# Both layer normalisations of a gated attention and expert block: from VectorE to ScalarE, with a shift per row

**Profile.** How to read it: one execution, slowest core, us unless ns; L and a number is a source line. 1 busy time by engine, 2 the same in 40 slices (tenths; PEclk the granted TensorE clock), 3 DMA queues, 4 the chain that set the end, 5 groups by cost and what they waited for, 6 DMA issues and landing times.

```text
span 854.4 us, 20882 instructions
## 1 busy us (share of the span) xinstructions
PE 788.2 (92%) x7117; PEld 586.3 (69%) x7118; DVE 642.4 (75%) x1372; ACT 463.8 (54%) x1535; POOL 403.8 (47%) x526
## 2 busy tenths in 40 slices
PE   5689999689999999999999999789999999999994
PEld 4356676466776776777777767667767777777773
DVE  5886899987988988988888877667687555555553
ACT  1386676455776776767767765734433333333331
POOL 2012155856636636645555553234466444444444
PEclk9799999799999999999999999999999999999998
DMA  8906711003003003003002001113467544432441
GB/s 266 326 7 208 212 36 32 1 2 102 8 2 105 6 5 104 4 18 93 2 29 83 1 15 62 33 62 77 70 127 148 107 75 73 73 63 52 71 65 19
DMA packets 58791, 60.74 MB, mean 71 GB/s; under 512 B 8913, under 2 KB 52561, under 8 KB 58705
## 3 DMA queue, kind: packets, MB, share of 16 engines
q1 hardware_dynamic: 42976, 42.19, 17.9%
q0 software_dynamic: 14304, 16.87, 11.3%
q10 hardware_dynamic: 1424, 0.55, 0.3%
HBM read 36.28 MB, written 25.13 MB: 72 GB/s over the span
## 4 chain that ended last, share of the span: by engine, by line
PE 71%; DVE 16%; ACT 5%; issue 4%; POOL 2%; DMA 1%; SPq 0%; DVEq 0%; ACTq 0%; POOLq 0%
PE banks L1582 15%; PE banks L1717 15%; PE banks L1620 14%; PE banks L1735 8%; PE banks L1650 5%; PE banks L1602 4%; PE banks L1725 2%; PE banks L1634 2%; DVE big L1159 2%; DVE big L1187 2%; PE banks L1710 2%; ACT big L979 2%; ACT big L993 1%; ACT big L967 1%; DMA big<-in_wq_t 1%
## 5 line engine op out<-in xcount | busy, mean ns | idle before, releaser
L1620 PE MATMUL banks<-mn,big 128*128 128x256 f16 x1536 | 179.1, 274 | 4.3 <-DVE big L1187 4.3
L922 POOL DMA_INDIRECT out<-big,mn x78 | 121.3, 1556 | 130.4 <-DVE big L1468 116.1
L1582 PE MATMUL banks<-xt_hi,mn 128*128 128x512 f16 x512 | 161.6, 388 | 17.5 <-DVE big L1187 11.8
L979 ACT ACTIVATE big<-big,nmax 128x64 f32<-128x64 f32 x512 | 170.1, 337 | 13.6 <-DVE nmax L1174 13.6
L1620 PEld LDWEIGHTS banks<-mn,big 128*128 128x128 f16 x1536 | 150.6, 98 | 28.6 <-issue 4.9
L1717 PE MATMUL banks<-big,mn 128*128 x936 | 165.2, 313 | 4.6 <-DVE mn L1460 2.7
L1046 ACT ACTIVATE mn<-banks,t_sc 128x352 f32<-128x352 f32 x78 | 43.2, 554 | 164.9 <-PE banks L1717 164.8
L967 ACT ACTIVATE big<-banks 128x1024 f16<-128x1024 f32 x64 | 64.8, 1013 | 114.1 <-PE banks L1582 114.1
L1717 PEld LDWEIGHTS banks<-big,mn 128*128 128x128 f16 x936 | 90.0, 98 | 42.1 <-issue 7.2
L1464 DVE TENSOR_TENSOR mn<-banks,mn 128x384 f16<-128x384 f32 x78 | 43.5, 558 | 91.5 <-ACT mn L1040 91.4
L891 POOL TENSOR_TENSOR big<-big,rinv 128x1024 f32<-128x1024 f32 x32 | 60.9, 1902 | 95.8 <-DVE rinv L1181 86.9
(11 more groups left out here) (222 smaller groups left out, 1271.9 us busy)
## 6 DMA issues: line engine op xcount, KB each, us to landing
mn<-expert_rows SPq DMA_DIRECT2D x78, 129.0 KB, 2.1
big<-in_w_gu_t SPq DMA_DIRECT2D x8, 704.0 KB, 7.1
out<-x_res SPq DMA_DIRECT2D x8, 512.0 KB, 3.2
x_res<-in_x SPq DMA_DIRECT2D x7, 512.0 KB, 9.8
expert_rows<-big SPq DMA_DIRECT2D x17, 129.0 KB
big<-in_wq_t SPq DMA_DIRECT2D x4, 512.0 KB, 11.0
ctx_t_s<-in_ctx_t SPq DMA_DIRECT2D x8, 256.0 KB, 3.0
ctx_s<-in_ctx SPq DMA_DIRECT2D x8, 256.0 KB, 3.5
```

Source lines behind the costliest of these rows:

```text
L922: pool.indirect_dma_start(out_rows, bass.IndirectOffsetOnAxis(ap=xg[i][:, D + 1:D + 2].bitcast(I32), axis=0), ys[i], None, bounds_check=B ...
L979: e = act.activation(one, one, ACT.Exp, bias=nmax[:, i:i + 1], accum_out=rsum[:, i:i + 1])
L1582: mm = pe.matmul(xo_ps[:, hh, :], w[:, kc, h, :], r[:, kc, :], start=(n == 0), stop=(n == 3 * KC - 1))
L1620: mm = pe.matmul(acc[:, j, :], o[:, hh, j * P:(j + 1) * P], w[:, h, :], start=(h == 0 and n == 0 and j % 2 == 0), stop=(h == H - 1 and n = ...
```

**Starting point.**

- time, median of 3 runs: 857.04 us (855.64 to 859.54)
- the profiled execution: 856.23 us, span 854.4 us
- TensorE (PE) busy: 788.2 us, 92%
- VectorE (DVE) busy: 642.4 us, 75%
- ScalarE (ACT) busy: 463.8 us, 54%
- GpSimd (POOL) busy: 403.8 us, 47%
- chain that ended last: PE 71%, DVE 16%, ACT 5%, issue 4%, POOL 2%

**Task.**

```python
def _layernorm(x, axis=-1, eps=1e-05):
    m = jnp.mean(x, axis=axis, keepdims=True)
    v = jnp.var(x, axis=axis, keepdims=True)
    return (x - m) / jnp.sqrt(v + eps)
...
    x = x + jnp.tanh(g_xattn[0]) * _L0_xattn_ref(_layernorm(x, axis=-1), ctx_1024, mask_BxS2_bf1, L0_xattn_Wq, L0_xattn_Wk, L0_xattn_Wv, L0_xattn_Wo)
    x = x + jnp.tanh(g_ffn[0]) * _L0_ffn_ref(_layernorm(x, axis=-1), L0_ffn_gate_w, L0_ffn_gate_b, L0_ffn_expert_bias, L0_ffn_w_gate_up, L0_ffn_w_down)
```

**Change tried.** Both normalisations become one ScalarE instruction per tile, `x * rstd + shift`, with a shift per row that GpSimd makes behind its Newton steps as minus mean times rstd. The two tensor_scalar loops of VectorE go; it keeps the copies of the row places in `row[...]`. In ScalarE's order the first normalisation stands behind the second half of the exponentials of quarter 1, ahead of the evictions of the head outputs; the second stands at the end of quarter 2, behind those evictions.

```diff
-            assert k == NW
-            pool.tensor_tensor(y2[:], y2[:], c_ln[:, 0:J], ALU.mult).then_inc(s_rstd, 1)
+            assert k + 2 == NW
+            pool.tensor_tensor(t2[:], mv2[:, :, 0], c_neg[:], ALU.mult).then_inc(s_nw, 1)
+            pool.tensor_tensor(y2[:], y2[:], c_ln[:, 0:J], ALU.mult).then_inc(s_nw, 1)
+            pool.wait_ge(s_nw, NW * (r + 1))
+            pool.tensor_tensor(shift2[:], t2[:], y2[:], ALU.mult).then_inc(s_rstd, 1)
...
-        def route_rows_first(dve, r):
-            dve.wait_ge(s_rstd, r + 1)
+        def route_rows_first(act, r):
+            act.wait_ge(s_rstd, r + 1)
+            if r >= 1:
+                act.wait_ge(s_scat, 16 * 2 * J * r)
+            for j in range(J):
+                b = act.activation(row[0][:, j, 0:D], x_res[:, r * J + j, :], ACT.Identity, bias=shift2[:, j:j + 1], scale=y2[:, j:j + 1])
+            b.then_inc(s_row, 1)
+
+        def route_row_places(dve, r):
             if r >= 1:
                 dve.wait_ge(s_scat, 16 * 2 * J * r)
-            for j in range(J):
-                b = dve.tensor_scalar(row[0][:, j, 0:D], x_res[:, r * J + j, :], mv2[:, j, 0:1], y2[:, j:j + 1], ALU.subtract, ALU.mult)
-            b.then_inc(s_row, 1)
...
-                    pool.tensor_tensor(y, y, c_ln[:, cols], ALU.mult).then_inc(s_lnr, 1)
+                    pool.tensor_tensor(y, y, c_ln[:, cols], ALU.mult).then_inc(s_lnn, 1)
+                    pool.wait_ge(s_lnn, k + 1)
+                    pool.tensor_tensor(t, mean_var[:, tiles, 0], y, ALU.mult).then_inc(s_lnr, 1)
+                    pool.wait_ge(s_lnr, 2 * n + 1)
+                    pool.tensor_tensor(shift[:, tiles], t, c_neg[:], ALU.mult).then_inc(s_lnr, 1)
...
+                def normalise(g):
+
+                    act.wait_ge(s_lnr, 2 * g + 2)
+                    act.wait_ge(s_x[g], 16)
+                    if g >= 1:
+                        act.wait_ge(s_xt, g)
+                    if g >= 3:
+                        act.wait_ge(s_lg, g - 2)
+                    for j in range(J):
+                        t = g * J + j
+                        n = act.activation(xn[:, j, :], x_res[:, t, :], ACT.Identity, bias=shift[:, t:t + 1], scale=rstd[:, t:t + 1])
+                    n.then_inc(s_xnorm, 1)
+
...
+                normalise(0)
                 xt_high(0)
...
                     exponentials(u, 1).then_inc(s_exp, 1)
+                    if q == 1 and g + 1 < G:
+                        normalise(g + 1)
...
                             outputs_high(u - 1, half)
+                    if q == 2 and g >= 1:
+                        route_rows_first(act, g - 1)
...
                     tile(t, t, t == 0, False)
+                    if t == L_ROWS:
+                        route_rows_first(act, G - 1)
...
                 token_stats(LN_SETS[0])
-                normalise(0)
...
-                    if q == 1 and g + 1 < G:
-                        normalise(g + 1)
                     if q == 2 and g + 1 < G:
                         xt_low(g + 1)
                     if q == 2 and g >= 1:
-                        route_rows_first(dve, g - 1)
+                        route_row_places(dve, g - 1)
...
                     if t == L_ROWS:
-                        route_rows_first(dve, r)
+                        route_row_places(dve, r)
```

More of the change, by code:

```diff
@@ L344, in bass_flamingo_gated_block @@
         t2 = sb("t2", [P, J])
+        shift2 = sb("shift2", [P, J])
+        shift = sb("shift", [P, TILES])
+        c_neg = sb("c_neg", [P, J])
         lg = sb("lg", [P, J, E])
@@ L428, in over_j @@
             return v.unsqueeze(1).to_broadcast([P, J, v.shape[-1]])
-        IOTAS = 17
-        RS, NW, SH, SM, TK, SL, PC = 4, 12, 2, 4, 11, 5, 2
+        IOTAS = 18
+        RS, NW, SH, SM, TK, SL, PC = 4, 14, 2, 4, 11, 5, 2
         def route_stats_tokens(dve, r):
@@ L847, in _ @@
                 made(pool.memset(c_ln[:], LN_SCALE))
+                made(pool.memset(c_neg[:], -1.0))
                 made(pool.memset(c_one[:], 1.0))
@@ L873, in first_newton @@
                     pool.wait_ge(s_lnseed, n + 1)
-                    k = NW * n
+                    k = (NW - 1) * n
                     for _ in range(3):
@@ L1077, in step @@
                     link(dve, s_dve, chain, ins)
[L1079 to L1089, removed]
                 def token_stats(groups):
```

**Outcome.** Faster: a run takes 0.69% less time than it did.

The changed kernel took 851.89 us in the median (850.94 to 853.01, 4 runs), the kernel before 858.29 us (855.64 to 860.40, 4 runs) beside it: a ratio of 0.9931, 95% interval 0.9915 to 0.9947, or 5.9 us less. Differences in us beside a ratio are worked out from the ratio, which leaves out two far longer executions (1646.38 us of the kernel before, 4603.68 us of the last experiment) that the medians count. The profiled execution of after took 853.01 us with a span of 851.2 us. The two profiled spans differ by only 3.2 us, since that of before was among the shorter of its runs and that of after was the longest of its own.

What follows compares the result with a forecast made beforehand. TensorE was taken to set the pace from mid-attention, VectorE to finish last early. Gains of 2.7, 1.5, 1 to 3 and 1 us, less 0.5 us, made some 6 us: 851.3 us, 80% between 847 and 856.5.

Steps and rivals of the forecast that it cites:

- VectorE ends last in the early groups: Attention: VectorE finishes last early, TensorE sets the pace from the middle; TensorE idles 14.8 us over 135 to 475 us.
- 1 to 3 us in the other early groups: Early attention groups, beyond the 1.5 us at 128 us: a further gain of 1 to 3 us.
- 2.7 us at the end of the attention: Second normalisation at 540 us, last unit but one: gain of 1.32 us waiting for GpSimd plus 1.39 us work.
- 1.5 us from the first normalisation: At 128.53 us on the chain of waits: VectorE's 1.57 us piece goes, gaining 1.5 us; GpSimd's 0.20 us steps end early.
- ScalarE needs 1.2 to 1.6 us for four tiles: ScalarE's gap of 1.33 us before the evictions: first normalisation delays one by at most 0.3 us, covered by TensorE's scores.
- Under 0.5 us in each later group: Later attention groups: a gain under 0.5 us in each, say 1 us together.
- 0.5 us lost at the start and in the expert tiles: Start and expert tiles: ScalarE waits for the shift, a loss of about 0.5 us.
- The feared slower end: Eight groups each make TensorE wait 1 us longer, gains near 2 us: 863 us; slower by over 0.5% had chance 0.08.

Runs made afterwards that it cites:

- the last experiment: The changed kernel with the first normalisation of groups 0 and 1 back on VectorE: 851.79 us against 858.96 us for the kernel before, ratio 0.9893.

**Why the prediction was right in sum and wrong in several of its terms.**

The forecast was 851.3 us with a range of 847 to 856.5 us; measured were 851.89 us. The attention goes in 32 units, four (quarters 0 to 3) for each of eight groups of tokens; the first normalisation is that of the next group, in quarter 1, the second that of the previous group, in quarter 2. Each was four instructions per group on VectorE and is four on ScalarE after the change.

**The main cause of the gain is that the second normalisation left VectorE. With it alone on ScalarE the kernel took 848.26 us against 857.73 us (by the ratio 7.4 us less); with the first normalisation alone on ScalarE it took 858.95 us (2.0 us more).** More than half lies in one unit of the first group, unit 6. There the four VectorE instructions took 6.13 us, because GpSimd worked on its expert splits at the same time. With only that group's second normalisation on ScalarE the kernel took 854.88 us against 858.96 us (by the ratio 3.7 us less), although the quarter-2 units of the other groups got 0.4 us longer.

- *VectorE ends last in the early groups; from the middle on TensorE sets the pace, and nothing taken from VectorE can shorten the time there.* Right for the early groups and for the stretch that was read, not for the later groups as a whole. (A unit is measured here from one start of VectorE's masking to the next.) Units 6 to 8 gained 5.2 us, while the stretch of 300 to 350 us, with TensorE busy 49.99 of 50 us before, had nothing to give. But that stretch lies between two places, at 289.00 and 351.57 us, where TensorE waited 0.60 us for VectorE's eviction of the head outputs; such a wait came once in each later group, and after the change the one near 289 us is gone.
- *1 to 3 us in the other early groups.* Mis-sized: 5.2 us. The only length that the forecast had for these four instructions was 1.39 us, from a later group. In unit 6 they took 6.13 us, because GpSimd began its expert splits at the moment its last step for the inverse root released VectorE. With the splits moved away and nothing else changed the four took 1.39 us, and units 6 to 8 fell by 4.0 us. The move to ScalarE gave part of its gain back in unit 7 (18.63 to 23.33 us), where GpSimd's splits, still running, now meet the scaling of the context rows. The timeline of that place before:

```profile
168.32 1.10 DVE L1126 TENSOR_SCALAR ctx_s<-ctx_s,scale_of,mask_tok 128x128 f32<-128x128 f32 x4
```

And after:

```profile
162.82 6.16 DVE L1149 TENSOR_SCALAR ctx_s<-ctx_s,scale_of,mask_tok 128x128 f32<-128x128 f32 x4
```

The same four instructions take 6.16 us instead of 1.10 us. The Trainium skill, page "SBUF — State Buffer", section "Who interferes with whom", states that VectorE and GpSimd share a pair of ports, which one instruction holds to its end while the other blocks fully; `tensor_scalar` and copies can contend, as they can run in a mode that takes both pairs of ports, and ScalarE never waits. The traces agree: 1.5 us per VectorE instruction beside splits of 1.36 to 1.54 us, while ScalarE's four normalising instructions took 2.08 us beside the splits of unit 6 and, for the first normalisation of the first group, 2.07 us at 13.27 us, when GpSimd was idle.

- *2.7 us at the end of the attention (1.32 us of waiting, 1.39 us of work).* Mis-sized: 1.0 us (unit 30, 14.53 to 13.52 us). With VectorE's part gone ScalarE's own work ends last there, as the chain of after shows:

```profile
526.28 1.23 DVE nmax L1197
...
530.30 0.91 ACT big L982
531.20 0.91 ACT big L1015
532.11 2.54 ACT big L1007 x15
...
534.66 0.59 ACT big L1021
...
535.27 2.48 DVE big L1210 x4
```

VectorE's eviction (L1210) now starts when ScalarE's first one (L1021) is done, and no earlier start of VectorE could help. A piece that leaves a chain is worth only its lead over the next.

- *1.5 us from the first normalisation, which stood on the chain at 128 us; GpSimd's added steps end well before ScalarE needs the shift.* Wrong in both: unit 5 got 0.3 us shorter, and units 0 to 4 lost 1.9 us in the profiled execution. In unit 1 ScalarE, idle for 0.57 us, waits for the Newton steps of group 1 and for the two more steps of the shift, ahead of the evictions that TensorE needs; in the later groups it does not wait for the shift. The chain of after in unit 1, from the steps of the shift on:

```profile
68.78 0.20 POOL nwt L893
68.98 0.07 issue
69.07 0.20 POOL shift L895
69.29 2.08 ACT big L999 x4
71.37 0.49 ACT big L1021
71.88 1.49 DVE big L1210 x3
```

Unit 1 took 15.35 us instead of 13.57 us. With the first normalisation of groups 0 and 1 back on VectorE it took 14.16 us, but units 0 to 4 as a whole came only from 81.69 to 81.16 us, so where the rest of the 1.9 us comes from stays open.

- *ScalarE needs 1.2 to 1.6 us for four tiles; an eviction is delayed by 0.3 us at most, which TensorE's scores cover.* The size was off: 2.06 us where the gap was 1.33 us, and units of quarter 1 got 0.5 us longer. The conclusion held: the unit behind it got the 0.5 us back (quarter 2, 16.56 us for 17.06 us with the first normalisation alone on ScalarE), and units 9 to 29 are no longer than before. The Trainium skill, page "ScalarE: Activation LUTs", section "What ACT_TABLE_LOAD costs", gives 186 ns plus 0.833 ns per element, about 93 ns more for each operand with a value per row, and an overlap of about 93 ns between neighbours; an estimate by that page is 585 ns for one and 2.06 us for four, and the trace has 588 ns and 2.06 us.
- *Under 0.5 us in each later group, 1 us together.* The size per group was right (a quarter-2 unit 0.97 us shorter, a quarter-1 unit 0.5 us longer, 0.45 us net); the 1 us together was too small: units 9 to 29 gained 2.9 us.
- *0.5 us lost at the start and in the expert tiles, where ScalarE waits for the shift.* The profiled execution lost more, 2.3 us up to unit 0 and 1.9 us after unit 31, and not by that wait. At the start the chain of after runs through TensorE's first 32 products. They end at 16.92 us, before at 14.97 us: TensorE waited 0.59 us for a piece of a weight (`in_wq_t`) in the midst of them, and the 16 behind it took 3.78 us where all 32 had taken 6.10 us. At the end TensorE's granted clock is lower (below). Why either comes with the change stays open.

So the terms were off and the sum was near, which was partly luck. The forecast's gains add up to 6.2 to 8.2 us and its loss is 0.5 us, which gives 5.7 to 7.7 us, of which it took some 6. In the profiled executions the gains were 9.4 us and the losses 6.1 us. How much of the losses belongs to the change is not shown: these two executions differ by 3.2 us, all of them by 5.9 us. Two terms were too large (the end of the attention, the first normalisation), and three too small (unit 6, the later groups, the losses). The feared slower end, 1 us of waiting for TensorE in each of eight groups, did not come: a quarter-1 unit got 0.5 us longer, and the unit behind it made that good.

**What to carry to other kernels.**

Before an instruction is moved off VectorE, look at what GpSimd does in that very stretch: here a VectorE instruction of 0.4 us cost 1.5 us beside a run of GpSimd's splits. The same work can be far worse at a later place in the program: with the second normalisation still on VectorE, but at the end of quarter 2, where GpSimd splits the next expert in every group, the kernel took 890.17 us against 857.73 us. On ScalarE it lay in a gap. Count a removed piece at its lead over the next chain, not at its length. Try each half of a change alone: here one half cost 2.0 us and the other brought 7.4 us.

**What the runs showed of the hardware.**

- VectorE instructions of two numbers per row wait for GpSimd as the wide ones do: with the splits moved by one unit, L661 took 1.39 us beside a split, 0.17 us elsewhere. VectorE's masking, which reads the PSUM banks, kept its time beside GpSimd (1.27 to 1.28 us in all 32 units, before and after).
- All three profiled executions with the first normalisation of the later groups on ScalarE (the whole change, the first normalisation alone, and groups 0 and 1 put back) began unit 0 at 40.64 to 41.03 us and took 312.5 to 312.7 us from unit 31 to the end; the other five began it at 37.97 to 38.93 us and took 310.6 to 311.3 us. What ties the two to the change is not shown. At the end TensorE's granted clock is lower: in the two stretches of after below it is 0.95 and 0.88 of full speed, so partly at 1.2 GHz in place of 2.4 GHz.

```profile
555.00:565.00 10.00, 7.82 (x68) 5.93 (x66) 7.14 (x18) 4.29 (x7) 3.18 (x7) 0.95 0.04 14
565.00:575.00 10.00, 9.26 (x66) 6.79 (x64) 3.85 (x8) 1.59 (x4) 5.84 (x6) 0.88 0.42 145
```

There 48 matmuls of the projection took 7.08 us, where they took 5.42 us before: 1.7 of the 1.9 us lost after unit 31. The clock falls in the two other kernels of the three as well (to 0.93 between 565 and 575 us with the first normalisation alone on ScalarE, to 0.94 and 0.89 in the two stretches with groups 0 and 1 put back); at that place of the program the other five show 1.00. TensorE had idled ahead of the fall (busy 7.82 of 10 us), but at the same place of the kernel before, between 560 and 570 us, it was also busy 7.82 of 10 us and kept its clock.
